# Experts: the next tile's rows are turned between the two halves of the second product

### Which function is being tuned?

```python
topk_s, topk_i = jax.lax.top_k(xf @ gate_w + gate_b, 2)
comb = (one_hot(topk_i, e) * softmax(topk_s)[..., None]).sum(1)
for eid in range(16):
    h = gelu(xf @ w1[eid] + b1[eid], approximate=False)   # 512 -> 1024
    y = h @ w2[eid] + b2[eid]                             # 1024 -> 512
    y = (y - mean(y)) / sqrt(var(y) + 1e-5) * gamma[eid] + beta[eid]
    out = out + comb[:, eid:eid + 1] * y
```

### What was edited?

The call `turn(g + 1)` moves from ahead of the second product to between its two halves. The wait for the split `w2` and the wait for a free `ps_y` now stand ahead of the turn. Nothing else changes.

```diff
                                     if f % 4 == 3:
                                         ins.then_inc(h_done, 1)
-                                turn(g + 1)
                                 pe.wait_ge(w2_ready, (pair * 2 + (b + 1)) * W2Q)
                                 pe.wait_ge(y_taken, g + 1)
                                 for i in range(2):
+                                    if i == 1:
+                                        turn(g + 1)
                                     pe.wait_ge(hT_ready, g * 2 + (i + 1))
                                     ins = product(pe, ps_y[:, :], lambda a, f: hT_hl[:, a, i * 4 + f, :],
                                                   lambda a, f: w2_hl[:, b, a, i * 4 + f, :], FC // 2,
```

### What did one profiled run look like?

How to read it: one execution, slowest core, us unless ns; L and a number is a source line. 1 busy time by engine, 2 the same in 40 slices (tenths; PEclk the granted TensorE clock), 3 DMA queues, 4 the chain that set the end, 5 groups by cost and what they waited for, 6 DMA issues and landing times. The chain is left out here.

```text
span 1252.0 us, 18117 instructions
## 1 busy us (share of the span) xinstructions
PE 1014.2 (81%) x5496; PEld 793.9 (63%) x5497; DVE 619.6 (49%) x1441; ACT 480.4 (38%) x895; POOL 216.6 (17%) x270
## 2 busy tenths in 40 slices
PE   1887983989998989987069988979997998935698
PEld 0333551878887878876058766867785886733464
DVE  8784845565565556554565453333233333226335
ACT  3975501653445453552023233323233322213443
POOL 3000000123222222223500012102302310221000
PEclk9898986899999989998579998999998999977999
DMA  3002035586568787582531244335433542343031
GB/s 114 1 2 102 34 120 211 168 338 204 204 193 291 253 273 271 193 293 92 142 110 35 78 158 136 78 124 135 101 93 126 119 93 84 68 134 139 29 117 58
DMA packets 73702, 172.59 MB, mean 138 GB/s; under 512 B 6816, under 2 KB 7216, under 8 KB 73136
## 3 DMA queue, kind: packets, MB, share of 16 engines
q1 hardware_dynamic: 59744, 134.13, 31.3%
q0 software_dynamic: 10304, 31.22, 9.8%
q10 hardware_dynamic: 3600, 6.56, 1.4%
HBM read 139.61 MB, written 32.28 MB: 137 GB/s over the span
## 5 line engine op out<-in xcount | busy, mean ns | idle before, releaser
L978 PE MATMUL ps_h<-rowsT,w_sb 128*128 128x128 f32 x1536 | 189.1, 288 | 19.6 <-DMA w_sb<-in_L_ffn_w 18.6
L978 PEld LDWEIGHTS ps_h<-rowsT,w_sb 128*128 128x128 f32 x1536 | 187.9, 204 | 23.8 <-issue 22.1
L102 PE MATMUL ps_y<-w_hl,hT_hl 128*128 128x512 f32 x576 | 140.6, 400 | 11.3 <-DVE hT_hl L1060 11.0
L102 PEld LDWEIGHTS ps_y<-w_hl,hT_hl 128*128 128x128 f32 x576 | 106.4, 188 | 39.4 <-DVE hT_hl L1060 15.5
L102 PE MATMUL ps_f<-w_hl,meanT 128*128 128x512 f32 x384 | 95.7, 400 | 2.5 <-DVEq L1664 2.5
L102 PE MATMUL ps_f<-w_hl,xnT 128*128 128x512 f32 x384 | 92.3, 389 | 0.0
L1021 ACT ACTIVATE hT<-ps_h,b1T 128x128 f32<-128x128 f32 x192 | 54.7, 368 | 90.9 <-PE ps_h L978 90.8
L1060 DVE TENSOR_TENSOR hT_hl<-hT,hT_hl 128x512 fp32r<-128x512 f32 x48 | 44.1, 920 | 89.1 <-ACT hT_hl L1026 84.9
L102 PEld LDWEIGHTS ps_f<-w_hl,meanT 128*128 128x128 f32 x384 | 74.0, 194 | 18.4 <-issue 2.7
L1045 DVE TENSOR_TENSOR w_hl<-w_sb,w_hl 128x1024 fp32r<-128x1024 f32 x64 | 74.1, 1220 | 21.5 <-ACT w_hl L1006 21.5
L102 PEld LDWEIGHTS ps_f<-w_hl,xnT 128*128 128x128 f32 x384 | 72.1, 188 | 15.0
(11 more groups left out here) (362 smaller groups left out, 1619.4 us busy)
## 6 DMA issues: line engine op xcount, KB each, us to landing
w_sb<-in_L_ffn_w SPq DMA_DIRECT2D x32, 2048.0 KB, 9.5
h_dram<-h SPq DMA_DIRECT2D x32, 257.0 KB, 3.1
x<-in_L_gnn_Wl SPq DMA_DIRECT2D x8, 1024.0 KB, 5.8
x<-in_L_gnn_Wr SPq DMA_DIRECT2D x8, 1024.0 KB, 5.5
f_sb<-in_L_ffn_f SPq DMA_DIRECT2D x2, 4096.0 KB, 15.2
y_dram<-y_out ACTq DMA_DIRECT2D x25, 256.0 KB, 5.0
count_dram<-count_rows SPq DMA_DIRECT2D x8, 512.0 KB, 2.6
affine<-in_L_ffn_b SPq DMA_DIRECT2D x16, 256.0 KB, 9.4
```

The source lines that it names most:

```text
L102: ins = pe.matmul(ps, left(a, i), right(b, i), start=start and u == 0, stop=stop and u == len(terms) - 1, **kw)
L978: ins = pe.matmul(ps_h[:, f, :], w1_sb[:, b, c, f * P:(f + 1) * P], rowsT[:, c, :], start=c == 0, stop=c == DC - 1)
```

### How fast was the old version?

| | |
|---|---|
| time, median of 3 runs | 1253.9 us (1253.78 to 1259.67) |
| the profiled execution's own time | 1253.65 us |
| its span | 1252.0 us |
| TensorE (PE) busy in the span | 1014.2 us, 81% |
| expert stage | about 218 to 585 us |
| TensorE busy from 218 to 585 us | 335.4 of 367 us |
| VectorE, ScalarE, GpSimd busy there | 207.6, 176.3, 95.5 us |
| TensorE's wait for `w1` by DMA there | 18.6 us in 5 waits |
| turns (L963), 25 of 4 matmuls | 15.5 us |

### What did the forecast say?

The prediction took TensorE's waits in the expert stage to set the time; half of 16 experts at 1.5 us and half at 0.8 us gave 18 us, the 8 us inside it, for 1271 us, range 1259 to 1281.

### What happened to the run time?

The edit cost 3.4% of the run time.

The changed kernel takes 1299.1 us (median of 4 runs, 1293.5 to 1301.1); the kernel before took 1254.5 us. The ratio of the two sets of runs is 1.034, with a 95% interval of 1.030 to 1.038 (the medians alone give 1.036): 3.4% slower. The forecast was 1271 us, with a range of 1259 to 1281 us.

A forecast was written before the change was run, and what follows sets the result against it.

The forecast's parts named there:

- What bounds the stage, and what the turn releases: Expert stage, 218 to 585 us: TensorE's waits set the time; a later turn starts ScalarE's split 1.7 us later, VectorE following.
- No hole to fill between the halves: Second product, tile at 350 us: first half ends at 352.98, second half's input is ready at 352.53, so no wait.
- The size of the wait: Sum over 16 experts of the delay passed to TensorE: half at 1.5 us, half at 0.8 us, 18 us.
- the 8 us for the turn that no longer hides a wait: 13 tiles waiting for the first half's input: TensorE waits 0.6 us longer, then pays the turn; inside the 18 us.
- The two terms: The delayed split chain, 18 us over 16 experts, and the turn no longer covering waits, 8 us, counted inside it.
- Tiles whose ScalarE was late anyway: These tiles, like those whose first product waits on its weight, have slack in VectorE and pay about 0.6 to 1.1 us.
- The clock: TensorE's matmuls in the expert stage: the prediction has no term for the granted clock.
- The turn's own place: TensorE's stream, second product: whether the turn standing between the halves itself costs time; the experiments' rival to the chain theory.
- The rival: From the experiments: the turn's exposed place between halves and the later gather cost the time; no chance given.

### Why was the prediction wrong?

**What bounds the stage, and what the turn releases: right.** The forecast was that ScalarE takes the turned rows, and does the split of the next expert's `w2` only after that; that VectorE's part of the split, y and its normalisation follow; and that the low part of the next tile's h comes last, with TensorE waiting for it. This is the main cause of the loss. With TensorE's stream as it was before and only the taking of the rows put off to the 14th of 24 matmuls, the kernel took 1291.9 us against 1252.2 us. No work of TensorE was moved in it. That its ratio of 1.033 is so near to the change's 1.034 is in part luck, as it put the chain off by 0.55 us more than the change does. With the turn in the middle and half of the split moved ahead of the taking of the rows, the kernel took 1249.7 us, and the loss was gone. The chain from the start of ScalarE's split to the next second product was 12.11 us before and 12.10 us after; it starts later, and TensorE gets every bit of it, because in the kernel before it already ended 1.23 us too late.

**No hole to fill between the halves: right.** The forecast was that the second half of h is ready when the first half of the product ends. No tile of the kernel before or after waits for the second half of h. In the changed kernel ScalarE is free at least 1.33 us before it can take the turned rows, even in tiles without a wait of TensorE.

**The size of the wait: wrong.** The forecast gave half of the experts 1.5 us and half 0.8 us, 18 us in all, and put the 8 us for the turn that no longer hides a wait inside it. TensorE's waits for the first half of h rose by 34.0 us, from 11.0 to 45.0. Ten tiles, and not eight, wait 3.49 us or more now; their waits grew by 2.6 us on average (26.3 us in all), where 1.5 us had been put, and the waits of the others grew by 7.8 us in all. Two steps failed:

- The two terms add up and don't overlap. In the tile that was looked at closely the product starts 3.51 us after the end of the first product, and 1.66 us before (0.43 us of turn and 1.23 us of wait). The chain's delay is thus 1.85 us (1.7 us had been worked out for the split), and the turn, which had filled 0.43 us of that gap, comes on top: the wait grew by 2.28 us. Three tiles that had waited 0.28 to 0.29 us, with no split ahead of them, show the turn's part alone: they wait 0.72 to 0.73 us now. It is 0.43 us, and not the 0.6 us of the forecast.
- Tiles whose ScalarE was late anyway, such as those in which it loads its table for Gelu, were counted as having slack in VectorE. They have none: the tile that waited 0.70 us before (product at 336.86 us) waits 3.51 us now (at 351.63 us). In the tile ahead of it ScalarE had taken the rows about 1.1 us after the start of the product (322.72 and 323.83 us) and started the split 2.02 us after it. Now the turn itself comes 2.9 us after that start, and the split 4.83 us: it is put off by 2.81 us, and not by the 1.7 us allowed.

Against this, the slower stage waited less for `w1`: 11.9 us in 6 waits, and not 18.6 us in 5. (The forecast's sum is itself 1 us short: 18 us on top of 1253.9 us are 1272 us.)

**The clock: left out of the sum.** The forecast priced every matmul as in the kernel before, and that step failed too. In each of the ten tiles with a wait of 3.49 us or more, the first half of the product takes 4.37 to 5.49 us where it takes 3.04 us elsewhere; that is 22.4 us. Ahead of them TensorE had stood idle for 3.49 to 3.83 us. Their granted clock is 0.50 to 0.65, where 0.50 is the lower level, 1.2 GHz, and it is back at 0.97 to 1.00 in the second halves. The Trainium skill ("TensorE: Matmul & The Clock Gate", Part 1) says that activity releases the throttle and that an idle array goes back to 1.2 GHz; this trace agrees, in all ten tiles. With six short transposes put into the idle stretch, which cut it to 2.85 us in the same kind of tile, only 4 first halves were slow, and the kernel took 1281.9 us. The kernel before had the same loss behind its five waits for `w1`, where a first product took up to 10.27 us and not 7.31: 10.9 us in all, and 5.1 us now. So the trace of the kernel before already showed such a cost.

The balance: 34.0 - 6.7 us of waits and 22.4 - 5.8 us of clock make 43.9 us of the stage's 45.3 us. What remains is in part slow turns (up to 1.03 us and not 0.60). So 27 us are waits, where 18 us had been expected, and 17 us are clock, where nothing had been.

**The turn's own place: nearly free.** The rival was that the turn costs by standing exposed between the halves, or by starting the gather of later rows late. With half of the split moved ahead of the taking of the rows in both kernels, the early turn took 1247.4 us and the late turn 1249.7 us, with overlapping intervals. With the late turn the waits for h are 10.4 us longer; 3.0 us of that are given back in the waits for the weights, and 4.4 us in first products that are slow behind those waits. A tile without waits takes as long in the changed kernel as before: 13.17 us from one first product to the next (360.54 to 373.71 us), and 13.18 us before (342.56 to 355.74 us). The gather does start later (GpSimd waits 112.1 us for turns in the changed kernel, and 31.7 us before), but no turn waits for gathered rows in either trace, other than the first one of the stage.

### What carries over to other kernels?

Before a small piece of work is moved on one engine, follow what its result releases on the next engine in program order: here 0.6 us of TensorE's work gated 3.9 us of ScalarE's and a 12.1 us chain that ended on TensorE again. Where such a chain already ends in a wait, however short, each further microsecond is passed on, and the work that had filled the gap no longer does. If the wait grows to some microseconds, look in the same trace for matmuls behind waits as long, and price those behind the new wait by them: the trace before had first products of 8.98 to 10.27 us, and not 7.31 us, behind waits of 2.74 to 4.78 us; and order the waiting engine's work so that what nobody's late result gates comes first.

### What did the runs show of the hardware?

The length of an idle stretch alone doesn't tell whether the clock falls. In the kernel before with only the taking of the rows put off, two waits of nearly the same length ended differently. These are the two products:

```profile
382.81 7.41 PE L989 MATMUL ps_y<-w_hl,hT_hl 128*128 128x512 f32 x24 [3.63 <-DVE hT_hl L1064]
...
452.96 5.86 PE L989 MATMUL ps_y<-w_hl,hT_hl 128*128 128x512 f32 x24 [3.61 <-DVE hT_hl L1064]
```

And these are stretches, with the granted clock third from the end: the start of the first product, the wait ahead of it, the start of the second product, the wait ahead of that.

```profile
382.81:386.20 3.39, 3.39 (x8) 2.74 (x9) 1.63 (x1) 0.00 (x0) 2.08 (x3) 0.51 0.66 255
379.18:382.81 3.63, 0.00 (x1) 0.00 (x1) 2.83 (x7) 1.47 (x5) 1.78 (x2) 1.00 0.94 345
452.96:456.00 3.04, 3.04 (x13) 2.50 (x14) 1.63 (x1) 0.00 (x0) 1.79 (x3) 1.00 0.37 140
449.35:452.96 3.61, 0.00 (x1) 0.01 (x1) 2.82 (x7) 1.46 (x5) 1.79 (x2) 1.00 1.02 392
```

Eight of that kernel's ten waits of 3.6 us or more were followed by slow matmuls and two weren't; in the changed kernel with the six transposes in the idle stretch, waits of 2.85 us went either way; in the changed kernel no wait for h of 2.14 us or less had a slow half behind it, while two waits for `w1` of 2.69 and 2.73 us were followed by first products of 9.04 and 7.41 us.

The low part of h takes VectorE 0.69 us on its own, but in the tiles that wait, two of them take 3.10 us, 1.55 us each on average, while GpSimd scales y. The Trainium skill ("GPSIMD Engine Reference", 1. Specifications) has GpSimd share its SBUF interfaces with VectorE, with contention for VectorE's instructions with two inputs in SBUF; the trace agrees in time (GpSimd at work from 382.66 to 385.61 us, the two low parts from 383.06 to 386.16 us). The kernel before had it too: 1.41 us for the first half of h in the same chain, with GpSimd at work from 362.84 us on.
